# Both chunks of an edge group in one 128-partition tile of the perceptron's middle rows (graph network, one Trainium2 core)

## The chip, the cores and the metric

The kernel runs on one core of one Trainium2 chip. The metric is the device time of one execution in microseconds (us), lower is better. Engines are named as the profile names them: PE is TensorE (PEld its loads of the stationary operand), DVE VectorE, ACT ScalarE, POOL GpSimd, SP SyncE, whose queue issues most transfers.

## The reference

Four graph layers run one after the other over 50,000 nodes of 128 features and 25,000 edges, sorted by destination; each ends in a residual and a layer norm. What the change touches is the weight of each edge in the third layer:

```python
row, col = (edge_index[0], edge_index[1])
edge_feat = jnp.concatenate([x[row], x[col]], axis=-1)      # 256 wide
h = jax.nn.gelu(edge_feat @ mlp_w1 + mlp_b1, approximate=False)   # 64 wide: the middle rows
edge_weight = jax.nn.sigmoid(h @ mlp_w2 + mlp_b2)[:, 0]           # one logit per edge
```

The weights then enter the degree of each node, `deg = segment_sum(ew)`, and the messages of that layer.

## The kernel before

The nodes are cut into 131 groups of 384 rows (`NG`). The edges that end in one group lie in two chunks of 128 edges (`K = 2`, one chunk per half of the group's nodes). The work is a sequence of passes over the 131 groups: a first stage that prepares messages (196 gathers of 128 edges), pass 0 (layer one), pass 1 (layer two), pass 2 (edge weights and degrees), pass 4 (layer three) and passes 5 and 6 (layer four). All data are fp32; TensorE runs one fp32 product as two instructions, so each product of the code below stands twice in the counts of the profile, and each has its own load of the stationary operand. Transposes take one instruction each, bf16 products too.

The order within a pass is written by hand. `run_steps` takes a list of (lag, stage); in step s it calls each stage for group s minus its lag, in the order of the list. Every engine walks its own list, and semaphores (`wait_ge`) tie them together.

In pass 2, TensorE's list is `[(8, degree_sums), (5, logits), (4, hidden), (3, dst_rows), (2, flip_sources)]`:

- `flip_sources` (L1555) transposes the two gathered chunks of source rows into bank 0; ACT copies them to `gT` (L931).
- `dst_rows` (L1565) picks the destination rows out of the group's 384 rows with a 0/1 matrix `sT` that DVE makes: one product of 256 columns and two of 128 (six instructions). ACT copies the result to `xdT` (L935).
- `hidden` (L1573, L1574) multiplies both by the halves of `mlp_w1`: the stationary operand is 128 rows by 64 columns, 256 edges stream past, and the result is 64 partitions by 256 columns of bank 4. ACT takes the Gelu into `hh` (L939).
- `logits` (L1581) has `hh` of one chunk as the stationary operand (64 rows by 128 columns) and `mw2` (64 by 1) as the moving one: two products, one column each.
- `degree_sums` (L1591, L1594) sums three bf16 parts of the edge weights per node with eight small products.

DVE's list in pass 2 is `edge_weight`, `degree_copy`, `edge_rest`, `sT_of`, `edge_mid`, `S_of`, `edge_low`, `factors`. `sT_of` (L1267, L1269) waits until `dst_rows` of two groups before has read its half of the two-deep `sT`; `edge_low` (L1288) releases `degree_sums`. `factors` computes inverse square roots for eight groups at a time and spreads this over seven of every eight steps. POOL gathers the source rows of pass 2 (L830), two gathers per group, eight groups ahead; it waits for `flip_sources`.

The small weights are loaded on SP's queue at the start (L531). Three engines wait for all `NW` of them: POOL ahead of the first gather of the first stage, DVE and PE.

Of the kernel before, what the change touches and what calls it, by code (L numbers as in the profile page):

```python
# [5 lines left out]
def gnn_kernel(nc, x, src, dst, edge_attr, edge_type, rel_w, rel_b, w_self, b_self, ln_g, ln_b,  # L6
# [19 lines left out]
    N, D = x.shape  # L26
# [3 lines left out]
    H = mlp_w1.shape[1]  # L30
# [19 lines left out]
    PARTS = 3  # L50
    NW = 18
    EPS_LN, EPS_Q = 1e-5, 1e-12

    ctx = ExitStack()
    with ctx:
# [46 lines left out]
        w1_sb = sb("w1_sb", [D, D])  # L102
        mw1 = sb("mw1", [D, 2, H])
        mb1 = sb("mb1", [H, 1])
        mw2 = sb("mw2", [H, 1])
        mb2 = sb("mb2", [P, 1])
# [101 lines left out]
        xdT = sb("xdT", [D, 2, GE])  # L208
        hh = sb("hh", [H, 4, K, P])
        th = sb("th", [P, 4, K])  # L210
# [295 lines left out]
        def _(sp):  # L506
# [10 lines left out]
            def row(v):  # L517
# [4 lines left out]
                     (gam[:, :], row(ln_g).to_broadcast((P, D))), (bet[:, :], row(ln_b).to_broadcast((P, D))),  # L522
                     (w1_sb[:, :], w1), (mw1[:, 0, :], mlp_w1[0:D, :]), (mw1[:, 1, :], mlp_w1[D:2 * D, :]),
                     (mb1[:, :], mlp_b1.rearrange("(n a) -> n a", a=1)), (mw2[:, :], mlp_w2),
                     (mb2[:, :], row(mlp_b2).to_broadcast((P, 1))), (cw[:, :], conv_w),
                     (qb[:, :], row(q_emb).to_broadcast((P, D)))]
            loads += [(bias_f[0:1, q, :], row(v)) for q, v in enumerate((b_self, b1, conv_b))]
            loads += [(b_rep[q * R:(q + 1) * R, :], rel_b) for q in range(PARTS)]
            assert len(loads) == NW
            for to, fro in loads:  # L530
                sp.dma_start(to, fro).then_inc(weights_in, 16)  # L531


            sp.wait_ge(consts, 1)
            sp.wait_ge(typ_ready, 1)
            sp.dma_start(typ16[0:1, 0:E].rearrange("a (p c) -> (a p) c", p=EP), typ_b[:, :]).then_inc(typ_out, 16)
# [171 lines left out]
        def _(pool):  # L708
            nc.gpsimd.memset(src_rows[:, 1, :], 0).then_inc(src_pad, 1)
            nc.gpsimd.memset(zero_pad[:, :], 0.0)  # L710
            nc.gpsimd.memset(dst_pad[:, :], -1.0)
            nc.gpsimd.memset(rec_pad[:, :, 0:1], 0)
# [5 lines left out]
            nc.gpsimd.memset(ones_row[:, :], 1.0)  # L718
            nc.gpsimd.memset(ones_col[:, :], 1.0)
            nc.gpsimd.memset(eps_col[:, :], EPS_LN)  # L720
            nc.gpsimd.memset(ew16[:, :, :, PARTS:PARTS + 1], 1.0)
# [116 lines left out]
        def _(act):  # L838
# [31 lines left out]
            def walk():  # L870

                gT1, dT1, hh1, th1 = gT[:, 0, 0, 0:EP], gT[:, 1, 0, 0:EP], hh[:, 0, 0, 0:EP], th[0:EP, 0, 0:1]
                with act.Fori(0, EC) as c:
                    act.wait_ge(one_T, c + 1)
                    nc.scalar.activation(gT1, bank[0][:, 0:EP], ACT.Copy)
                    nc.scalar.activation(dT1, bank[0][:, P:P + EP], ACT.Copy).then_inc(one_Tc, 1)
                    act.wait_ge(one_hid, c + 1)
                    nc.scalar.activation(hh1, bank[4][0:H, 0:EP], ACT.Gelu, bias=mb1[:, 0:1]).then_inc(one_hh, 1)
                    act.wait_ge(one_log, c + 1)
                    nc.scalar.activation(th1, bank[5][0:EP, 0:1], ACT.Tanh, scale=0.5, bias=mb2h[0:EP, 0:1]).then_inc(one_th, 1)  # L880
# [56 lines left out]
            def gelu(g, u, n):  # L937
                act.wait_ge(hp_done.sem, hp_done.at(2, g))
                nc.scalar.activation(flat(hh, u % 4), bank[4][0:H, 0:GE], ACT.Gelu, bias=mb1[:, 0:1]).then_inc(hh_done.sem, 1)  # L939

# [450 lines left out]
        def _(pe):  # L1391
# [44 lines left out]
            def walk(p):  # L1436

                with pe.Fori(0, EC) as c:
                    pe.wait_ge(one_diag, chunk(p, c) + 1)
                    nc.tensor.matmul(bank[1][0:EP, 0:EP], ones_sq, diag_n, start=True, stop=True).then_inc(one_bc, 1)  # L1440
                    if p == 2:
                        pe.wait_ge(one_src, among((1, 2), p, c) * 16 + 16)
                        pe.wait_ge(one_dst, c * 16 + 16)
                        nc.tensor.transpose(bank[0][:, 0:EP], rows_s, ident[0:EP, 0:EP])
                        nc.tensor.transpose(bank[0][:, P:P + EP], rows_d, ident[0:EP, 0:EP]).then_inc(one_T, 1)
                        pe.wait_ge(one_Tc, c + 1)
                        nc.tensor.matmul(bank[4][0:H, 0:EP], mw1[:, 0, :], gT[:, 0, 0, 0:EP], start=True, stop=False)
                        nc.tensor.matmul(bank[4][0:H, 0:EP], mw1[:, 1, :], gT[:, 1, 0, 0:EP], start=False, stop=True).then_inc(one_hid, 1)
                        pe.wait_ge(one_hh, c + 1)
                        nc.tensor.matmul(bank[5][0:EP, 0:1], hh[:, 0, 0, 0:EP], mw2[:, :], start=True, stop=True).then_inc(one_log, 1)  # L1450
                    pe.wait_ge(one_val, chunk(p, c) + 1)
# [116 lines left out]
            def hidden(g, u, n):  # L1568
                pe.wait_ge(Tc_done.sem, Tc_done.at(2, g))
                pe.wait_ge(xdc_done.sem, xdc_done.at(2, g))  # L1570
                if not early(g, 1):
                    pe.wait_ge(hh_done.sem, hh_done.at(2, g - 1))
                nc.tensor.matmul(bank[4][0:H, 0:GE], mw1[:, 0, :], flat(gT, u % 4), start=True, stop=False)  # L1573
                nc.tensor.matmul(bank[4][0:H, 0:GE], mw1[:, 1, :], xdT[:, u % 2, :], start=False, stop=True).then_inc(hp_done.sem, 1)  # L1574

            def logits(g, u, n):
                pe.wait_ge(hh_done.sem, hh_done.at(2, g))
                if not early(g, 1):
                    pe.wait_ge(th_done.sem, th_done.at(2, g - 1))
                for k in range(K):  # L1580
                    ins = nc.tensor.matmul(bank[5][:, k:k + 1], hh[:, u % 4, k, :], mw2[:, :], start=True, stop=True)  # L1581
                ins.then_inc(ep_done.sem, 1)

# [58 lines left out]
```

## Time and profile before

| | |
|---|---|
| three runs | 2838.36, 2838.62, 2840.34 us (median 2838.62) |
| the profiled execution | 2838.47 us, of which the span from first to last instruction is 2836.7 us |
| PE busy | 2484.5 us (88%) |
| DVE busy | 2245.9 us (79%) |
| POOL busy | 1915.5 us (68%) |
| ACT busy | 1482.7 us (52%) |
| granted TensorE clock, mean | 0.975 |
| first stage and pass 0 | about 0 to 1020 us |
| pass 1, pass 2 | about 1025 to 1370 us, 1370 to 1787 us |
| pass 4, pass 5, pass 6 | about 1788 to 2148, 2150 to 2495, 2495 to 2837 us |

A share of busy time is a mean over passes with different limits, so it says little about one pass. The views below are of pass 2, from where it runs evenly: a timeline gives the start and length of instructions (neighbours of one kind merged, with their count), the chain of waits gives the work that ended last, and the windows give busy times of a stretch. The length of a TensorE instruction holds its way through the array, so instructions that follow each other overlap, and what one costs is read from start to start.

### The profile page before, as it was taken

To read this page: it belongs to the slowest core of one execution; us is meant where nothing else is said; L and a number is where in the kernel's file an instruction comes from. 1 tells how busy PE (TensorE), PEld (TensorE's weight loads), DVE (VectorE), ACT (ScalarE), POOL (GpSimd) and SP (SyncE) were. 2 spreads that over 40 slices of the span, in tenths; PEclk is the share of its full clock that TensorE was granted. 3 is DMA by queue.
4 is the path that set the end of the run, shared out by engine and by line. 5 is a ranking of instruction groups with operands and counts; after the bars stand their busy time and mean duration, and the time that the engine had idled before them with its cause. 6 is when DMAs were issued, how large, how long until landed. Compare 5 with 4: busy or idle time off the path is not lost.

```text
span 2836.7 us, 64896 instructions
## 1 busy us (share of the span) xinstructions
PE 2484.5 (88%) x18991; PEld 2191.1 (77%) x18991; DVE 2245.9 (79%) x9800; ACT 1482.7 (52%) x4143; POOL 1915.5 (68%) x1950
## 2 busy tenths in 40 slices
PE   6999999967777759999799999699996888878887
PEld 5889999856666658888577777588886887878887
DVE  7999998559999968888689998688885545467776
ACT  0111111049999967777444444599993111135655
POOL 5555555149999977777566664577775777767776
PEclk9999999989999989999899999899998999999999
DMA  3233332146666648998778888477776989866765
GB/s 97 83 87 91 88 91 80 51 111 168 173 174 168 162 136 250 252 250 252 185 188 185 188 184 164 125 207 204 204 205 205 278 276 280 276 220 208 217 209 180
DMA packets 632838, 507.33 MB, mean 179 GB/s; under 512 B 152106, under 2 KB 605122, under 8 KB 632469
## 3 DMA queue, kind: packets, MB, share of 16 engines
q1 hardware_dynamic: 415980, 288.27, 36.4%
q0 software_dynamic: 48192, 98.93, 15.0%
q10 hardware_dynamic: 168297, 115.75, 13.2%
q8 instruction: 167, 2.74, 0.4%
q14 instruction: 202, 1.65, 0.2%
HBM read 308.85 MB, written 193.82 MB: 177 GB/s over the span
## 4 chain that ended last, share of the span: by engine, by line
PE 27%; ACT 11%; DMA 11%; POOL 7%; issue 6%; DVE 2%; SPq 0%; ACTq 0%; POOLq 0%; DVEq 0%
POOL G L830 7%; PE bank L1565 5%; DMA xh<-hx 5%; ACT o L891 5%; PE bank L1477 4%; ACT r L971 4%; DMA G<-x,rec_tab 3%; PE bank L1573 3%; DMA G<-h,rec_tab 3%; PE bank L1581 2%; PE bank L1473 2%; PE bank L1544 2%; PE bank L1574 2%; PE bank L1492 2%; PE bank L1498 2%
## 5 line engine op out<-in xcount | busy, mean ns | idle before, releaser
L830 POOL DMA_INDIRECT G<-x,rec_tab x786 | 751.0, 955 | 341.2 <-issue 191.2
L1417 PE MATMUL bank<-w_rel,xm 128*128 128x128 f32 x3920 | 493.4, 281 | 0.0
L1477 PE MATMUL bank<-G,S 128*128 128x128 f32 x3144 | 486.3, 278 | 0.0
L1417 PEld LDWEIGHTS bank<-w_rel,xm 128*128 128x128 f32 x3920 | 456.0, 193 | 13.1
L1477 PEld LDWEIGHTS bank<-G,S 128*128 128x128 f32 x3144 | 421.5, 195 | 0.0
L891 ACT ACTIVATE o<-r,nbb,rsb 128x128 f32<-128x128 f32 x786 | 329.5, 483 | 22.2 <-issue 11.3
L830 POOL DMA_INDIRECT G<-x2w,rec_tab x262 | 255.8, 976 | 119.8 <-issue 75.0
L830 POOL DMA_INDIRECT G<-h,rec_tab x262 | 247.3, 944 | 92.4 <-issue 66.5
L1043 DVE SCALAR_TENSOR_TENSOR xm<-typ_bc,bank 128x512 f32<-128x512 bf16 x490 | 296.4, 669 | 0.0
L741 POOL DMA_INDIRECT gat<-in_x_dram,src_c x196 | 210.9, 1076 | 113.3 <-PE bank L1405 53.4
L849 ACT ACTIVATE msum<-bank 128x512 f32<-128x512 f32 x49 | 29.3, 597 | 489.7 <-PE bank L1417 489.7
L908 ACT ACTIVATE yT<-bank 128x384 f32<-128x384 f32 x393 | 213.5, 543 | 135.3 <-PE bank L1498 110.0
L1492 PE MATMUL bank<-S,G 128*128 128x192 f32 x1048 | 217.5, 331 | 50.9 <-DMA xa<-x 23.8
L899 ACT ACTIVATE sdb<-mvb,eps_col 128x3 f32<-128x3 f32 x524 | 177.6, 339 | 132.0 <-DVE mvb L1217 130.0
L1195 DVE TENSOR_SCALAR S<-node_iota,drel_tab,simw_tab 128x192 f32<-128x192 f32 x524 | 220.2, 463 | 0.3 <-DVE S L1374 0.3
L1473 PE MATMUL bank<-xa,half_ident 128*128 128x128 f32 x786 | 161.3, 287 | 64.4 <-DVE S L1195 23.8
L982 ACT ACTIVATE o<-bank 128x384 f32<-128x384 f32 x131 | 64.2, 490 | 281.1 <-PE bank L1477 257.4
L1380 DVE SCALAR_TENSOR_TENSOR hx<-o,xa 128x384 f32<-128x384 f32 x131 | 73.2, 559 | 172.1 <-DMA xh<-hx 153.9
L1492 PEld LDWEIGHTS bank<-S,G 128*128 128x128 f32 x1048 | 166.7, 193 | 52.4 <-issue 29.4
L1473 PE MATMUL bank<-xa,ident 128*128 128x128 f32 x786 | 160.0, 286 | 52.0 <-DMA G<-h,rec_tab 34.4
L891 ACT ACTIVATE o<-hx,nbb,rsb 128x128 f32<-128x128 f32 x393 | 188.5, 671 | 0.0
L1473 PEld LDWEIGHTS bank<-xa,half_ident 128*128 128x128 f32 x786 | 120.1, 193 | 78.7 <-DVE S L1195 41.3
(197 smaller groups left out, 5881.6 us busy)
## 6 DMA issues: line engine op xcount, KB each, us to landing
xa<-x SPq DMA_DIRECT2D x393, 192.0 KB
x<-o SPq DMA_DIRECT2D x262, 192.0 KB
x<-o ACTq DMA_DIRECT2D x131, 192.0 KB
xa<-x ACTq DMA_DIRECT2D x131, 192.0 KB
h<-o ACTq DMA_DIRECT2D x131, 192.0 KB
xh<-hx SPq DMA_DIRECT2D x131, 192.0 KB
xa<-xh SPq DMA_DIRECT2D x131, 192.0 KB
xa<-in_x_dram SPq DMA_DIRECT2D x130, 192.0 KB
```

Source lines behind the costliest of these rows:

```text
L741: pool.indirect_dma_start(gat[:, n % GRING, :], None, x, bass.IndirectOffsetOnAxis(ap=src_c[:, n:n + 1], axis=0)).then_inc(gat_in[n % GRIN ...
L830: pool.indirect_dma_start(G[:, u, k, 0:W if p == 4 else D], None, ps["gather"], bass.IndirectOffsetOnAxis(ap=rec_tab[:, g, k, 0:1], axis=0 ...
L891: ins = nc.scalar.activation(o[:, u % 4, j, :], source(u)[:, j, :], ACT.Identity, scale=rsb[:, u % 4, j:j + 1], bias=nbb[:, u % 4, j:j + 1])
L899: nc.scalar.activation(to[:, u % 4, :], m[:, u % 4, :, 1], ACT.Sqrt, bias=eps_col[:, 0:1]).then_inc(done.sem, 1)
L908: nc.scalar.activation(flat(yT, u % 4), bank[u % 2][:, 0:J * D], ACT.Copy).then_inc(Tc_done.sem, 1)
L1043: ins = nc.vector.scalar_tensor_tensor(out=xm[:, b % 2, r_, :], in0=typ_bc[:, b % 2, :], scalar=float(r_), in1=bank[b % 2][:, :], op0=ALU. ...
L1195: ins = nc.vector.tensor_scalar(to, node_iota[:, :, :], cell(drel_tab, g, k), w, ALU.is_equal, op)
L1417: ins = nc.tensor.matmul(to, xm[:, b % 2, r_, c * MC:(c + 1) * MC], w_rel[:, r_ * D:(r_ + 1) * D], start=False, stop=(r_ == R - 1))
L1473: nc.tensor.matmul(bj(u % 4)[:, j, :], half_ident[:, :] if p == 5 else ident[:, :], xa[:, u, j, :], start=True, stop=False)
L1477: ins = nc.tensor.matmul(bj(u % 4)[:, j, :], tile_S(u, k)[:, j, :], G[:, u, k, 0:D], start=False, stop=(k == K - 1))
L1492: nc.tensor.matmul(own_half(bj(u % 2), k), G[:, u, k, 0:D], tight_S(u, k), start=(k == 0), stop=False)
L1565: ins = nc.tensor.matmul(bank[3][:, k0 * P:k1 * P], xa[:, u, j, :], sT[:, u % 2, j, k0 * P:k1 * P], start=(j == 1), stop=(j == J - 1))
```

## The change

The stationary operand of `hidden` becomes 128 columns wide: `mw1z` holds the 64 columns of `mlp_w1` between two blocks of 64 zero columns, and a window of 128 columns begins either at the first or at the second block. With it, chunk 0 lands in partitions 0 to 63 and chunk 1 in partitions 64 to 127 of the same 128 columns of bank 4; four products add up in one bank, each with 128 edges. `hh` is then 128 partitions by 128 columns, the Gelu runs on that, and `mw2` is 128 by 2, block diagonal, so that one product gives both columns of logits. Two more weight loads and three more memsets stand at the start; the two loads of `mw2` go behind the wait for POOL's first memsets.

```diff
-    NW = 18
+    NW = 20
-        mw1 = sb("mw1", [D, 2, H])
-        mb1 = sb("mb1", [H, 1])
-        mw2 = sb("mw2", [H, 1])
+        mw1z = sb("mw1z", [D, 2, 3 * H])
+        mb1 = sb("mb1", [K * H, 1])
+        mw2 = sb("mw2", [K * H, K])
-        hh = sb("hh", [H, 4, K, P])
+        hh = sb("hh", [K * H, 4, P])
...
-                     (mb1[:, :], mlp_b1.rearrange("(n a) -> n a", a=1)), (mw2[:, :], mlp_w2),
+                     (mb1[0:H, :], mlp_b1.rearrange("(n a) -> n a", a=1)), (mb1[H:K * H, :], mlp_b1.rearrange("(n a) -> n a", a=1)),
...
             sp.wait_ge(consts, 1)
+            for k in range(K):
+                sp.dma_start(mw2[k * H:(k + 1) * H, k:k + 1], mlp_w2).then_inc(weights_in, 16)
...
+            nc.gpsimd.memset(mw2[:, :], 0.0)
...
+            for side in (0, 2):
+                nc.gpsimd.memset(mw1z[:, :, side * H:(side + 1) * H], 0.0)
...
-                nc.scalar.activation(flat(hh, u % 4), bank[4][0:H, 0:GE], ACT.Gelu, bias=mb1[:, 0:1]).then_inc(hh_done.sem, 1)
+                nc.scalar.activation(hh[:, u % 4, :], bank[4][0:K * H, 0:P], ACT.Gelu, bias=mb1[:, 0:1]).then_inc(hh_done.sem, 1)
...
-                nc.tensor.matmul(bank[4][0:H, 0:GE], mw1[:, 0, :], flat(gT, u % 4), start=True, stop=False)
-                nc.tensor.matmul(bank[4][0:H, 0:GE], mw1[:, 1, :], xdT[:, u % 2, :], start=False, stop=True).then_inc(hp_done.sem, 1)
+                for k in range(K):
+                    nc.tensor.matmul(bank[4][0:K * H, 0:P], mw1z[:, 0, (1 - k) * H:(3 - k) * H], gT[:, u % 4, k, :], start=(k == 0), stop=False)
+                for k in range(K):
+                    ins = nc.tensor.matmul(bank[4][0:K * H, 0:P], mw1z[:, 1, (1 - k) * H:(3 - k) * H], xdT[:, u % 2, k * P:(k + 1) * P],
+                                           start=False, stop=(k == K - 1))
+                ins.then_inc(hp_done.sem, 1)
...
-                for k in range(K):
-                    ins = nc.tensor.matmul(bank[5][:, k:k + 1], hh[:, u % 4, k, :], mw2[:, :], start=True, stop=True)
-                ins.then_inc(ep_done.sem, 1)
+                nc.tensor.matmul(bank[5][:, 0:K], hh[:, u % 4, :], mw2[:, :], start=True, stop=True).then_inc(ep_done.sem, 1)
```

What is left out is the same change in `walk`, a branch for edges that don't fit in the chunks, which this input doesn't take.

TensorE in an even step of pass 2, before (out<-stationary,moving by name, then result partitions x columns; an fp32 product counts once here):

```order
L1591 MATMUL bank<-ew,S 128x4 x6
L1594 MATMUL bank<-ew,S 128x4 x2
L1581 MATMUL bank<-mw,hh 128x1 x2
L1573 MATMUL bank<-gT,mw 64x256
L1574 MATMUL bank<-xdT,mw 64x256
L1565 MATMUL bank<-sT,xa 128x256
L1565 MATMUL bank<-sT,xa 128x128 x2
L1555 MATMUL bank<-ident,G 128x128 x2
```

and now (the lines have moved by 6 to 9):

```order
L1599 MATMUL bank<-ew,S 128x4 x6
L1602 MATMUL bank<-ew,S 128x4 x2
L1590 MATMUL bank<-mw,hh 128x2
L1580 MATMUL bank<-gT,mw1z 128x128 x2
L1582 MATMUL bank<-xdT,mw1z 128x128 x2
L1571 MATMUL bank<-sT,xa 128x256
L1571 MATMUL bank<-sT,xa 128x128 x2
L1561 MATMUL bank<-ident,G 128x128 x2
```

The order of the stages stays. The two products with 64 result partitions and 256 columns have become four of 128 by 128, and the two logit products one; every product of the step now has 128 result partitions.

SP's queue among the weight loads at the start, before:

```order
L531 DMA mw<-in_L_gnn_mlp_w_dram 128x64 x2
L531 DMA mb<-in_L_gnn_mlp_b_dram 64x1
L531 DMA mw<-in_L_gnn_mlp_w_dram 64x1
L531 DMA mb<-in_L_gnn_mlp_b_dram 128x1
L531 DMA cw<-in_L_gnn_conv_w_dram 128x128
L531 DMA qb<-in_L_gnn_question_emb_dram 128x128
L531 DMA bias_f<-in_L_gnn_b_self_dram 1x128
L531 DMA bias_f<-in_L_gnn_b_dram 1x128
L531 DMA bias_f<-in_L_gnn_conv_b_dram 1x128
L531 DMA b_rep<-in_L_gnn_relation_bias_dram 10x128 x3
L536 DMA typ<-typ_b 125x200
```

and now:

```order
L532 DMA mw1z<-in_L_gnn_mlp_w_dram 128x64 x2
L532 DMA mb<-in_L_gnn_mlp_b_dram 64x1 x2
L532 DMA mb<-in_L_gnn_mlp_b_dram 128x1
L532 DMA cw<-in_L_gnn_conv_w_dram 128x128
L532 DMA qb<-in_L_gnn_question_emb_dram 128x128
L532 DMA bias_f<-in_L_gnn_b_self_dram 1x128
L532 DMA bias_f<-in_L_gnn_b_dram 1x128
L532 DMA bias_f<-in_L_gnn_conv_b_dram 1x128
L532 DMA b_rep<-in_L_gnn_relation_bias_dram 10x128 x3
L537 DMA mw<-in_L_gnn_mlp_w_dram 64x1 x2
L539 DMA typ<-typ_b 125x200
```

One load more of `mb1` has taken the place of the load of `mw2`, and two loads of `mw2` now stand behind `b_rep`, which was the last weight, and ahead of the `typ` stores.

## Rows read from the trace of the kernel before

**Rows 1.** Windows: stretch, length, busy us by engine (instructions), clock, DMA share, GB/s.
```profile
1400.00:1770.00 370.00, 370.00 (x2952) 291.49 (x2952) 331.38 (x1871) 170.81 (x492) 225.85 (x239) 1.00 0.85 184
...
1052.00:1077.00 25.00, 25.00 (x174) 21.93 (x174) 21.44 (x112) 18.76 (x52) 18.94 (x20) 1.00 0.90 249
```

**Rows 2.** Chain of waits, pass 2: start us, length us, what.
```profile
1397.04 1.07 PE bank L1565 x6
...
1773.45 1.07 PE bank L1565 x6
```

**Rows 3.** Timeline of TensorE, one step of pass 2: start us, length us, what.
```profile
1576.11 0.60 PE L1581 MATMUL bank<-mw,hh 64*128 64x1 f32 x4
1576.64 0.65 PE L1573 MATMUL bank<-gT,mw 128*64 128x256 f32 x2
1577.12 0.59 PE L1574 MATMUL bank<-xdT,mw 128*64 128x256 f32 x2
1577.65 1.14 PE L1565 MATMUL bank<-sT,xa 128*128 128x256 f32 x6
1578.63 0.38 PE L1555 MATMUL bank<-ident,G 128*128 128x128 f32 x2
1578.85 0.29 PE L1591 MATMUL bank<-ew,S 128*128 128x4 bf16 x6
1579.00 0.19 PE L1594 MATMUL bank<-ew,S 128*128 128x4 bf16 x2
1579.12 0.27 PE L1581 MATMUL bank<-mw,hh 64*128 64x1 f32 x1
```

**Rows 4.** The same timeline in narrow windows: single products beside the shape changes.
```profile
1576.46 0.25 PE L1581 MATMUL bank<-mw,hh 64*128 64x1 f32 x1
...
1577.34 0.38 PE L1574 MATMUL bank<-xdT,mw 128*64 128x256 f32 x1
...
1578.18 0.61 PE L1565 MATMUL bank<-sT,xa 128*128 128x128 f32 x4
```

**Rows 5.** Waits from 1400 to 1770 us: total us, times, longest us.
```profile
ACT hh L939 <- PE bank L1574: 90.9, 122, 0.7
...
POOL G L830 <- PE bank L1555: 79.9, 99, 2.0
...
PEld bank L1565 <- issue: 45.8, 119, 0.4
...
DVE S L1267 <- PE bank L1565: 27.6, 65, 0.8
```

**Rows 6.** Timeline of VectorE, pass 2: one step, and one step without a wait.
```profile
1512.17 0.17 DVE L1275 TENSOR_SCALAR ew<-th 128x2 bf16<-128x2 f32 x1
...
1512.45 0.16 DVE L1280 TENSOR_TENSOR ew_rest<-ew_tab,ew 128x2 f32<-128x2 f32 x1
1512.65 0.48 DVE L1267 TENSOR_SCALAR S<-dst_bc,rec_tab 128x128 bf16<-128x128 f32 x2
...
1515.20 0.17 DVE L1275 TENSOR_SCALAR ew<-th 128x2 bf16<-128x2 f32 x1
...
1587.95 0.16 DVE L1280 TENSOR_TENSOR ew_rest<-ew_tab,ew 128x2 f32<-128x2 f32 x1
1588.04 0.48 DVE L1267 TENSOR_SCALAR S<-dst_bc,rec_tab 128x128 bf16<-128x128 f32 x2
```

**Rows 7.** Timeline of GpSimd, pass 1: every second gather.
```profile
1052.26 0.95 POOL L830 DMA_INDIRECT G<-x,rec_tab  x1 [0.30 <-PE bank L1498]
...
1054.77 0.94 POOL L830 DMA_INDIRECT G<-x,rec_tab  x1 [0.30 <-PE bank L1498]
```

**Rows 8.** Timeline, the start of the kernel.
```profile
9.69 0.58 SPq L531 DMA_DIRECT2D mw<-in_L_gnn_mlp_w_dram  x1
...
12.80 1.02 SPq L531 DMA_DIRECT2D b_rep<-L_gnn_relation_bias_dram  x3
...
15.81 1.15 POOL L741 DMA_INDIRECT gat<-in_x_dram,src_c  x1 [9.45 <-DMA b_rep<-L_gnn_relation_bias_dram]
```

More of the change, by code:

```diff
@@ L522, in _ @@
                      (gam[:, :], row(ln_g).to_broadcast((P, D))), (bet[:, :], row(ln_b).to_broadcast((P, D))),
-                     (w1_sb[:, :], w1), (mw1[:, 0, :], mlp_w1[0:D, :]), (mw1[:, 1, :], mlp_w1[D:2 * D, :]),
-                     (mb1[:, :], mlp_b1.rearrange("(n a) -> n a", a=1)), (mw2[:, :], mlp_w2),
+                     (w1_sb[:, :], w1), (mw1z[:, 0, H:2 * H], mlp_w1[0:D, :]), (mw1z[:, 1, H:2 * H], mlp_w1[D:2 * D, :]),
+                     (mb1[0:H, :], mlp_b1.rearrange("(n a) -> n a", a=1)), (mb1[H:K * H, :], mlp_b1.rearrange("(n a) -> n a", a=1)),
                      (mb2[:, :], row(mlp_b2).to_broadcast((P, 1))), (cw[:, :], conv_w),
@@ L528, in _ @@
             loads += [(b_rep[q * R:(q + 1) * R, :], rel_b) for q in range(PARTS)]
-            assert len(loads) == NW
+            assert len(loads) + K == NW
             for to, fro in loads:
@@ L870, in walk @@
             def walk():
-                gT1, dT1, hh1, th1 = gT[:, 0, 0, 0:EP], gT[:, 1, 0, 0:EP], hh[:, 0, 0, 0:EP], th[0:EP, 0, 0:1]
+                gT1, dT1, hh1, th1 = gT[:, 0, 0, 0:EP], gT[:, 1, 0, 0:EP], hh[0:H, 0, 0:EP], th[0:EP, 0, 0:1]
                 with act.Fori(0, EC) as c:
@@ L877, in walk @@
                     act.wait_ge(one_hid, c + 1)
-                    nc.scalar.activation(hh1, bank[4][0:H, 0:EP], ACT.Gelu, bias=mb1[:, 0:1]).then_inc(one_hh, 1)
+                    nc.scalar.activation(hh1, bank[4][0:H, 0:EP], ACT.Gelu, bias=mb1[0:H, 0:1]).then_inc(one_hh, 1)
                     act.wait_ge(one_log, c + 1)
@@ L1446, in walk @@
                         pe.wait_ge(one_Tc, c + 1)
-                        nc.tensor.matmul(bank[4][0:H, 0:EP], mw1[:, 0, :], gT[:, 0, 0, 0:EP], start=True, stop=False)
-                        nc.tensor.matmul(bank[4][0:H, 0:EP], mw1[:, 1, :], gT[:, 1, 0, 0:EP], start=False, stop=True).then_inc(one_hid, 1)
+                        nc.tensor.matmul(bank[4][0:H, 0:EP], mw1z[:, 0, H:2 * H], gT[:, 0, 0, 0:EP], start=True, stop=False)
+                        nc.tensor.matmul(bank[4][0:H, 0:EP], mw1z[:, 1, H:2 * H], gT[:, 1, 0, 0:EP], start=False, stop=True).then_inc(one_hid, 1)
                         pe.wait_ge(one_hh, c + 1)
-                        nc.tensor.matmul(bank[5][0:EP, 0:1], hh[:, 0, 0, 0:EP], mw2[:, :], start=True, stop=True).then_inc(one_log, 1)
+                        nc.tensor.matmul(bank[5][0:EP, 0:1], hh[0:H, 0, 0:EP], mw2[0:H, 0:1], start=True, stop=True).then_inc(one_log, 1)
                     pe.wait_ge(one_val, chunk(p, c) + 1)
```

## The prediction

> **What bounds the kernel now.** I read the windows first, to see which engine is full in the part of the program that the change touches. From 1400 to 1770 us, the even part of pass 2, TensorE is busy for all 370 us at a granted clock of 1.00, DVE for 331.38 us, ACT for less than half and POOL for 225.85 us [rows 1]. The chain of waits then says whether a full TensorE is also the one that sets the pace. It is: the chain stays on TensorE, and its `dst_rows` piece returns from 1397.04 to 1773.45 us, 125 steps apart [rows 2], so a step takes 376.41 / 125 = 3.011 us. The timeline of TensorE [rows 3] splits such a step, from start to start: eight bf16 products 0.025 us apart (0.175 to the start of the last one), 0.095 to the first logit product, logits 0.53, the two halves of `hidden` 0.48 and 0.53, `dst_rows` 0.98, transposes 0.22. That is 3.01 us.
>
> In these numbers something doesn't fit the work. Single products [rows 3, 4] show what each costs when nothing is in the way: 256 fp32 columns take 0.22 us (1577.12 to 1577.34), 128 columns with a load of 128 stationary columns 0.1125 (1578.18 to 1578.63, four of them), a one-column product behind such a load 0.117 (1576.11 to 1576.46, three of them). But wherever the shape of the stationary operand changes, TensorE loses time. From the last logit product (64 rows) to `hidden` (64 columns) 0.18 us pass instead of 0.11, and the first half of `hidden` takes 0.48 instead of 0.44. From the last `hidden` product to the first of `dst_rows` it is 0.31 instead of 0.22 (1577.34 to 1577.65), and the first two of `dst_rows` take 0.53 instead of 0.44 (1577.65 to 1578.18). Together this is about 0.29 us of every step. The waits show the same place from the loads' side: the load for `dst_rows` stands idle for 45.8 us, 119 times, with nothing that it waits for [rows 5].
>
> **The change, part by part.** *Logits:* four instructions become two. A product with a full 128 x 128 fp32 load and two columns isn't in the trace; below it lies the bf16 product of four columns (0.025), above it the fp32 one of one column (0.117). It is nearest to the latter, since its load is the same 128 fp32 columns, and I take 0.11: 0.22 us in place of 0.53. The step into it, 0.095 before, becomes 0.11, as the load has no long product to hide under.
>
> *Hidden:* four instructions of 256 columns become eight of 128 columns with 128 stationary columns. The same number of columns stream by; zeros cost as much as weights. The nearest row is the four `dst_rows` products, 0.1125 each; the bounds are 0.11 (half of 0.22) and 0.22 (load and stream one after the other). I take 0.11: 0.88 us in place of 1.01.
>
> *Dst_rows* isn't edited, but now follows products of its own shape: 2 x 0.22 + 4 x 0.11 = 0.88 in place of 0.98. Transposes (0.22) and bf16 products stay.
>
> TensorE's step is then 0.175 + 0.11 + 0.22 + 0.88 + 0.88 + 0.22 = 2.49 us, and 2.49 + 0.29 = 2.78 if the losses at the changes of shape should stay although the shapes have gone.
>
> *Gelu:* 128 x 128 in place of 64 x 256 on ACT, which waits for `hidden` for 90.9 us [rows 5]; it gets shorter if anything, and I cost it at nothing, under TensorE's step. If that cover went, it would be late for the logits of the next step only, which start long after it.
>
> **What is late next.** At 2.49 us TensorE isn't the slowest any more. POOL needs 2.51 us for the two gathers of a group where it sets the pace, in pass 1 (1052.26 to 1054.77) [rows 7]; in pass 2 it idles 79.9 us for the transposes [rows 5]. DVE is slower still. Its busy time is 331.38 us over 370 / 3.011 = 122.9 steps, 2.70 us a step [rows 1]. From the other side, its wait for `dst_rows` (L1267) sums to 27.6 us [rows 5], and (370 - 27.6) / 122.9 = 2.79. The truth lies between, since the wait is counted only from the end of L1280 on. A step with three chained factor operations goes from 1512.17 to 1515.20, 3.03 us, with 0.20 us from L1280 to L1267; where nothing is waited for, 0.09 us is enough [rows 6]. So 0.11 us is lost, of which the idle view sees 0.04, because L1280 itself runs 0.16. With 0.07 us more in each step, DVE needs (370 - 27.6 - 122.9 x 0.07) / 122.9 = 2.72 us in the mean, some 2.92 in the heaviest steps and less where no factors are due. TensorE will wait for DVE (for `edge_low`, at `degree_sums`) in the heavy steps.
>
> **The sum.** 125 steps at 3.011 - 2.72 = 0.29 us give 36.4 us; the few steps at the end, where the pipeline runs empty, perhaps 1 us more. The start gives back a little: the last weight was `b_rep`, three loads from 12.80 on, and POOL's first gather at 15.81 waits for it. Now two `mw2` loads follow, each about 0.6 us of SP's queue, as the one at 9.69 was [rows 8]. That is 1.2 us (between 0, if something later hides it, and 2.5) for POOL, DVE and PE, and for the `typ` stores behind. The memsets lie in POOL's 9.45 us of idle time there [rows 8]. So 2838.47 (the profiled execution, which lies 0.15 us under the median of the runs) - 36.4 - 1.0 + 1.2 = **2802 us**. With DVE at 2.70 and 2.79 the same sum gives 2800 and 2811.
>
> **Rivals.**
> *The losses at the changes of shape stay* (they belong to waits or to fp32, not to shapes). TensorE's step is 2.78 and bounds again: 125 x 0.23 = 28.8 us, about 2810. Against it: the transposes pass to bf16, another type but the same shape, with 0.22 us for two, so no loss. The Trainium skill (TensorEngine Tiling (Array Packing), Key Properties) says that a change of tiling mode drains TensorE. By that rule they go; the gaps of [rows 4] agree, and I give this rival 0.07.
>
> *Transfers bound it.* The DMA share in the window is 0.85, and 0.90 in pass 1, where POOL was the slowest [rows 1]. If 0.90 were all there is, the step could not fall under 3.011 x 0.85 / 0.90 = 2.84: 125 x 0.17 = 21 us, about 2817. Against it: no wait of the five engines in the even part names a landing. Chance 0.07.
>
> *Slower: the new loads aren't hidden.* If a 128-column load could not run under the product before it, each of the eight `hidden` products would cost its load and its stream, 0.22 us, so 0.88 us more: a step of 3.37, and 2838.5 + 125 x 0.36 + 1.2 = about 2885. It decides from five such loads on, as 5 x 0.11 is more than the 0.52 us gained. Against it: the four `dst_rows` products of 128 columns have such loads and start 0.1125 apart [rows 4]. The Trainium skill (TensorE: Matmul & The Clock Gate, Part 3) says that loads overlap running products only when the row groups differ, which here they don't. By that rule this rival is what happens; the trace disagrees with its 0.1125 us, and I give it 0.03.
>
> *Nothing moves in pass 2* (the step is held by something that I take for TensorE's work), and the start costs its 1.2 us: about 2840, chance 0.03.
>
> **How the numbers follow.** The forecast, DVE as the bound of pass 2, has 0.80 and reaches from 2797 to 2812 by its bounds. The range to be given, **2795 to 2816**, takes in the first rival and a few us by which the starts of the next passes may fall otherwise. What this kernel's measurement can tell from no change is about 0.2%, 5.7 us. Forecast and first two rivals are faster by more than that (0.94), the third is slower (0.03), the last the same (0.03).
>
> **What would show it.** In the profile after: the chain of pass 2 moves from TensorE to DVE; `hidden` is eight instructions about 0.11 us apart; the load for `dst_rows` no longer idles without cause; DVE no longer waits for `dst_rows`; steps are uneven, some 2.9 us in the heaviest and less where no factors are due; the first gather starts near 17 us. Wrong would be: an even step at or above 2.78 us with TensorE full, `hidden` products 0.2 us apart, or a wait for a landing in pass 2.

## The result, and the profile after

The change makes the kernel faster, by a third of what was forecast. Beside the kernel before on one chip, the median of seven runs is **2826.25 us** (2821.85 to 2831.67) against 2838.62 (2836.42 to 2841.28): a ratio of 0.995, interval [0.994, 0.996]. The profiled execution took 2827.43 us, 11.0 less than that of before.

Where the 11 us come from can be read from the first and last transposes of pass 2. One line's view, before (L1555) and after (L1561):

```profile
L1555 PE MATMUL bank<-ident,G x262: 272/273/475, 1380.2 to 1771.5; 128*128 128x128 f32 x131
L1561 PE MATMUL bank<-ident,G x262: 272/273/472, 1384.0 to 1760.5; 128*128 128x128 f32 x131
```

The last pair begins at 1760.3, so pass 2 runs for 376.3 us; before it was 391.1 (1380.2 to 1771.3). That is 14.8 us won. All that lies ahead of pass 2 has become 3.8 us longer, and from the last transposes to the end it is 1065.4 us in both. -14.8 + 3.8 = -11.0.

TensorE does what was predicted. Its timeline, one step of pass 2 in which it waits for nothing (start us, length us, what):

```profile
1578.10 0.30 PE L1599 MATMUL bank<-ew,S 128*128 128x4 bf16 x6 [0.22 <-issue]
1578.26 0.19 PE L1602 MATMUL bank<-ew,S 128*128 128x4 bf16 x2
1578.31 0.36 PE L1590 MATMUL bank<-mw,hh 128*128 128x2 f32 x2
1578.54 0.69 PE L1580 MATMUL bank<-gT,mw1z 128*128 128x128 f32 x4
1579.07 0.61 PE L1582 MATMUL bank<-xdT,mw1z 128*128 128x128 f32 x4
1579.51 1.04 PE L1571 MATMUL bank<-sT,xa 128*128 128x256 f32 x6
1580.39 0.38 PE L1561 MATMUL bank<-ident,G 128*128 128x128 f32 x2
1580.61 0.29 PE L1599 MATMUL bank<-ew,S 128*128 128x4 bf16 x6
```

From 1578.10 to 1580.61 it is 2.51 us where [rows 3] had 3.01. The logits take 0.23 (0.53 before), `hidden` 0.53 + 0.44 = 0.97 (1.01), `dst_rows` 0.88 (0.98), the transposes 0.22.

DVE then sets the pace, but not all the time. In the windows (stretch, length, busy us of PE, PEld, DVE, ACT, POOL with their instructions, clock, DMA share, GB/s) it is nearly full in the first 100 us, and after that neither DVE nor TensorE is:

```profile
1400.00:1500.00 100.00, 96.17 (x969) 89.82 (x967) 97.30 (x544) 48.12 (x150) 76.06 (x79) 1.00 0.89 210
1500.00:1600.00 100.00, 92.09 (x895) 85.01 (x893) 92.53 (x531) 43.73 (x137) 67.78 (x71) 0.97 0.87 195
1600.00:1700.00 100.00, 90.21 (x880) 83.32 (x880) 90.91 (x520) 43.27 (x135) 64.77 (x68) 0.98 0.87 191
```

The starts of the transposes give the steps. Of the last 125 steps, 115 take 2.724 us in the mean, and ten take 3.4 to 7.5, 49.8 us together. At 2.724 those ten would have taken 27.2: the stalls cost some 22.5 us. The chain of waits (start us, length us, what) shows what a stall is:

```profile
1543.97 8.89 DMA dst_bc<-dst_row
1552.88 0.48 DVE S L1273 x2
1553.37 0.65 DVE sT L1275 x3
...
1556.61 1.71 PE bank L1571 x6
...
1576.79 0.89 PE bank L1571 x6
...
1577.91 0.72 SPq L651
...
1582.68 2.29 SPq L651
...
1589.34 1.78 SPq L664
```

A load of `dst_bc` (the destination numbers of a chunk, spread to 128 partitions, from which DVE makes `sT` and its bf16 partner) takes 8.89 us to land, and DVE waits for it. Later the chain is on SP's queue itself: the issue of one `dst_bc` load (L651) takes up to 2.29 us, that of the copy of x2's rows into the table of the next layer (`copy_rows`, L664) 1.78. In [rows 2] no such piece stood between the `dst_rows` pieces. One line's view, DVE's first reader of `dst_bc`, says how long it waited in all (us, times), after:

```profile
  DMA dst_bc<-dst_row: 24.4, 13
  PE bank L1571: 8.5, 14
```

and before (L1267):

```profile
  PE bank L1565: 33.6, 71
  DMA dst_bc<-dst_row: 9.8, 2
```

Most of the wait for TensorE has gone, as forecast, and a wait for a landing has come. Some 10 of the 24.4 us are the start of the pass, so DVE's waits for landings are not all of the 22.5 us. Behind some stalls the granted clock of TensorE fell from the upper of its two levels, 2.4 GHz, to the lower, 1.2 GHz. Its mean from 1400 to 1760 us (after, then before):

```profile
1400.00:1760.00 360.00, 331.48 (x3222) 307.99 (x3220) 331.16 (x1880) 159.39 (x496) 231.41 (x242) 0.97 0.87 192
1400.00:1760.00 360.00, 360.00 (x2875) 283.60 (x2874) 322.67 (x1822) 166.22 (x479) 225.85 (x239) 1.00 0.85 186
```

The missing 0.03 of 360 us is some 20 us at the lower level, which make TensorE's work up to 10 us longer (an estimate, half of the 20). How much of the stalls' cost this is was not measured.

The waits of [rows 5], now from 1400 to 1750 us:

```profile
ACT hh L945 <- PE bank L1582: 86.0, 117, 1.7
...
PEld bank L1599 <- DVE ew L1294: 40.8, 58, 3.1
...
DVE S L1273 <- DMA dst_bc<-dst_row: 14.6, 11, 2.6
```

The load for `dst_rows`, 45.8 us idle without a cause before, has left the list. And SP's queue has lost its spare time. Its own waits from 1400 to 1745 us, before:

```profile
SPq L661 <- DMA xa<-x: 56.3, 38, 4.4
SPq L636 <- PE bank L1565: 7.5, 8, 2.0
```

and after:

```profile
SPq L664 <- DMA xa<-x: 22.8, 14, 3.7
```

The start, third, has become longer by more than the sum had (timeline):

```profile
12.84 1.02 SPq L532 DMA_DIRECT2D b_rep<-L_gnn_relation_bias_dram  x3
13.91 1.12 SPq L537 DMA_DIRECT2D mw<-in_L_gnn_mlp_w_dram  x2
17.69 1.16 POOL L747 DMA_INDIRECT gat<-in_x_dram,src_c  x1 [11.02 <-DMA mw<-in_L_gnn_mlp_w_dram]
```

The first gather starts at 17.69 instead of 15.81 [rows 8], now released by the last `mw2` load.

### The profile page after: what moved, and what is told of

The parts are those of the page before. It is cut to its first block, busy times and chain, and to the rows that moved or that the text cites. A ratio compares the mean times of both kernels' runs of the same rounds, so it can differ in the third digit from the quotient of the medians.

```text
span 2825.7 us, 65424 instructions
## 1 busy us (share of the span) xinstructions
PE 2447.2 (87%) x19253; PEld 2211.2 (78%) x19253; DVE 2249.7 (80%) x9800; ACT 1470.0 (52%) x4143; POOL 1917.0 (68%) x1953
## 4 chain that ended last, share of the span: by engine, by line
DMA 14%; ACT 11%; PE 11%; issue 7%; POOL 7%; DVE 7%; SPq 6%; POOLq 0%; DVEq 0%; ACTq 0%
DMA xh<-hx 9%; POOL G L836 7%; ACT o L897 5%; ACT r L977 4%; SPq L651 3%; DMA G<-h,rec_tab 3%; PE bank L1483 2%; ACT yT L914 2%; PE bank L1550 2%; PE bank L1498 2%; SPq L664 2%; PE bank L1504 2%; PE bank L1479 1%; DVE hx L1386 1%; DVE S L1201 1%
```

## The experiments

Three theories stood after the result. **Queue:** SP's queue, which issues the `dst_bc` loads, the copies and the column stores, is backed up. **Engines:** the 16 DMA engines together can't move a step's bytes in 2.72 us. **Uneven steps:** DVE's heavy steps cost more than its light ones give back.

The runs were made on four chips, each beside the kernel before; which chip the result comes from is not known. Times of different chips are compared only where the text says so. The change itself did not run on chip 1. Pass 2 is from the first transposes to the last; "late" is what DVE's first reader of `dst_bc` waited for it (some 10 us of it, in one or two waits, are the start of the pass in every run); share and GB/s are the windows' from 1400 to 1700 us. These come from the one profiled execution, which can lie some us from the median: that of e1_dinv_on_act took 2839.06 us, the least of its twelve.

| chip, run | us | ratio, interval | pass 2 | late, us (times) | share, GB/s |
|---|---|---|---|---|---|
| 1, before | 2860.09 | | | | |
| 1, e1_dinv_on_act | 2848.84 | 0.996 [0.994, 0.998] | 388.8 | 9.7 (2) | 0.89, 190 |
| 1, e3_copy_on_act | 2832.16 | 0.990 [0.988, 0.992] | 374.4 | 9.5 (1) | 0.89, 197 |
| 1, e4_even_factors | 2858.63 | 0.998 [0.997, 1.000] | 396.9 | 44.1 (28) | 0.84, 185 |
| 1, e5_mw2_apart | 2853.97 | 0.998 [0.996, 0.999] | 398.7 | 42.6 (26) | 0.87, 185 |
| 2, before | 2856.62 | | | | |
| 2, e0_change | 2850.20 | 0.998 [0.997, 0.999] | 388.2 | 35.8 (27) | 0.86, 189 |
| 2, e6_no_dst_rows | 2812.63 | 0.984 [0.983, 0.986] | 353.2 | 10.9 (2) | 0.73, 161 |
| 2, e9_before_no_dst | 2847.05 | 0.997 [0.995, 0.998] | 390.2 | 9.9 (2) | 0.66, 145 |
| 2, e8_copy_act_even_apart | 2819.75 | 0.988 [0.987, 0.990] | 364.4 | 10.2 (2) | 0.90, 201 |
| 3, before | 2845.01 | | | | |
| 3, e12_one_row | 2809.88 | 0.988 [0.986, 0.990] | 355.4 | 10.4 (2) | 0.74, 160 |
| 3, e7_no_dst_even | 2803.81 | 0.986 [0.984, 0.989] | 352.4 | 8.9 (2) | 0.72, 161 |
| 4, before | 2852.74 | | | | |
| 4, e14_change_again | 2843.27 | 0.997 [0.995, 0.998] | 386.9 | 35.0 (25) | 0.88, 191 |
| 4, e13_third_xa | 2816.99 | 0.988 [0.986, 0.990] | 361.0 | 15.0 (6) | 0.80, 156 |
| 4, e15_copy_on_act_again | 2823.42 | 0.990 [0.988, 0.992] | 368.6 | 11.3 (4) | 0.90, 198 |
| 4, e16_best_again | 2826.29 | 0.992 [0.990, 0.993] | 371.1 | 9.6 (2) | 0.89, 198 |

### Do the transfers take back the gain?

The `dst_bc` loads are left out after the first eight groups, in the change and in the kernel before:

```diff
-                    if p == 0 or p in DROW_PASSES:
+                    if p == 0 or (p in DROW_PASSES and g < RING):
...
-                    dve.wait_ge(side_in[u], side_count(p, u, n))
+                    dve.wait_ge(side_in[u], side_count(p, u, 0))
```

> The changed kernel without the dst_bc loads after the first eight groups (the slots keep the rows of those groups, so the destination rows and the counts of edges with the same destination come out wrong). All instructions of the compute engines stay. It takes 256 packets of 512 bytes a group off the DMA engines and two issues a group off SP's queue. Theory T (transfers and SP's queue hold the step above what DVE needs): no stalls, steps of 2.53 to 3.0 us with a mean of 2.70 to 2.78, pass 2 some 355 to 362 us from first to last flip, and 28 to 38 us under the kernel before on the same chip. If DVE or something else made the stalls, pass 2 stays at 375 to 400 us.

> The kernel before the change, with the same dst_bc loads left out as in the run without destination rows of the changed kernel (same outputs go wrong). TensorE bounds its pass 2 with 3.01 us a step, whatever the transfers do: the time stays within 4 us of the kernel before. The difference between this run and the changed kernel without the loads is then what the change is worth where transfers don't bind: 30 to 38 us by the forecast's step of 2.72.

The change itself on the same chip:

> The changed kernel itself, on the chip of the three others, since chips differ in their transfers (the kernel before took 2839 us on one and 2860 on another). Against the kernel before of the same chip: ratio 0.993 to 0.999, pass 2 at 2.85 to 3.05 us a step with stalls for dst_bc.

The windows of the three from 1400 to 1700 us, e6_no_dst_rows:

```profile
1400.00:1700.00 300.00, 287.26 (x2877) 266.73 (x2875) 290.33 (x1670) 142.22 (x443) 218.94 (x228) 1.00 0.73 161
```

e9_before_no_dst:

```profile
1400.00:1700.00 300.00, 300.00 (x2386) 235.90 (x2387) 266.51 (x1508) 138.49 (x399) 203.05 (x207) 1.00 0.66 145
```

e0_change:

```profile
1400.00:1700.00 300.00, 270.06 (x2625) 250.73 (x2624) 268.61 (x1524) 129.65 (x404) 200.63 (x210) 0.97 0.86 189
```

Without the loads no step of the change is over 3.3 us, and the last 125 take 2.719 us in the mean, the 2.72 of the forecast; DVE is busy for 290.33 of 300 us. The kernel before gains nothing from the same removal in pass 2: its step stays 3.011. Its whole time is 9.6 us under that of the kernel before all the same, where at most 4 were expected. The kernel before has no trace from this chip, so where the 9.6 us lie is open. With the transfers out of the way the change is worth 2847.05 - 2812.63 = 34.4 us, 37.0 in pass 2. With them, pass 2 of the change is 388.2 - 353.2 = 35.0 us longer on this chip. The terms for TensorE and DVE came out as forecast; the `dst_bc` loads, with what they take of SP's queue and of the DMA engines, took the gain back.

### Uneven steps

The nine chained operations of the inverse square root are spread two to a step over five steps, where three steps had three each. First in the change as it is:

```diff
-                elif step < 3 + NEWTON:
-                    link(nc.vector.tensor_tensor(out=nt_a, in0=nt_y, in1=nt_y, op=ALU.mult))
...
+                    for q in range((step - 3) * 2, min((step - 2) * 2, 3 * NEWTON)):
+                        if q % 3 == 0:
+                            link(nc.vector.tensor_tensor(out=nt_a, in0=nt_y, in1=nt_y, op=ALU.mult))
...
-            STEPS = 4 + NEWTON
+            STEPS = 5 + NEWTON
```

> The changed kernel, with the factor operations of DVE spread over eight steps, at most two chained ones in each, in place of three Newton steps with three chained operations and one step with none. The arithmetic is the same. Rival V (uneven steps): the steps of 2.9 to 3.0 us and those of 2.53 both become about 2.7, and the time falls by 0.05 to 0.1 us a step, 6 to 12 us, to 2814 to 2820. Theory Q alone: the stalls for dst_bc stay where SP's queue sets the mean, and the time falls by less than 4 us, 2822 to 2828.

It gained nothing: pass 2 took 396.9 us, as in e5_mw2_apart (398.7) on the same chip, which leaves pass 2 as the change has it. Then where the transfers don't bind:

> The changed kernel without the dst_bc loads after the first eight groups (sT is built from stale rows), with the factor operations of DVE spread over all eight steps instead of seven, at most two chained ones in a step. It tests whether the uneven load of VectorE costs anything once transfers don't bind. If the mean of VectorE's work sets the pace: 2.70 to 2.72 us a step, as in the run without the loads, pass 2 near 353 us. If heavy steps cost more than light ones give back (queues between the engines too short to level them): the mean falls toward 2.6 us, pass 2 near 340 us, some 13 us faster than without the loads alone.

352.4 us against 353.2 and 355.4 in the other runs that take `dst_bc`'s volume away, and 2.715 us a step against 2.719: heavy and light steps level out. DVE's mean sets the pace, and the theory of uneven steps falls. (The three runs are from two chips.)

### Queue or engines?

Each `dst_bc` load keeps its place in SP's queue but writes one partition:

```diff
+                                rows = P if g < RING else 1
-                                sp.dma_start(dst_bc[:, u, k * P:(k + 1) * P], dst_row[0:1, bass.ds(e0, P)].to_broadcast((P, P))).then_inc(side_in[u], 16)
+                                sp.dma_start(dst_bc[0:rows, u, k * P:(k + 1) * P], dst_row[0:1, bass.ds(e0, P)].to_broadcast((rows, P))).then_inc(side_in[u], 16)
```

> The changed kernel, where after the first eight groups of pass 2 each dst_bc load writes one partition instead of 128 (the same number of transfers on SP's queue, with their waits and semaphores; 0.5 KB instead of 64 KB each; sT is then built from stale rows). It tells the number of issues on SP's queue from the volume that they move. If what the 16 DMA engines have to move is the limit: as without these loads, pass 2 near 353 us, no step over 3.4 us, some 36 us faster than the change on the same chip, and the copies behind them issued in about 0.4 us. If it is the queue's own work (so many issues of 0.4 to 0.5 us, and the waits in front of them): pass 2 stays near 385 us, with late landings of dst_bc.

Pass 2 took 355.4 us, so the number of loads isn't what costs. But the run doesn't separate the two theories as cleanly as it was meant to: with one partition an issue takes 0.228 us in the median instead of 0.46 to 0.51 in the traces of the change, so that SP's queue was relieved too. The next run takes as many bytes off ACT's queue and leaves SP's as it is:

```diff
+                rows = P if g < RING else P // 3
-                act.dma_start(xa[:, u, :, :], by_tile(x2[cut(g, GN), :])).then_inc(xa_in[u], 16)
+                act.dma_start(xa[0:rows, u, :, :], by_tile(x2[cut(g, GN), :])[0:rows]).then_inc(xa_in[u], 16)
```

> The changed kernel, where after the first eight groups of pass 2 the load of the group's own rows (xa, on ACT's queue) brings 42 of 128 partitions: 129 KB less in each step, as much as the two dst_bc loads of a step write (128 KB), but on the other queue; SP's queue keeps all its transfers (the stale rest of xa is multiplied in its place). If the limit is what the 16 DMA engines move in all: as much relief as where dst_bc wrote one partition, pass 2 near 355 us, no late dst_bc, some 35 us faster than the change on the same chip. If the limit is what stands on SP's own queue: pass 2 stays where the change has it on this chip (between 376 and 388 us), with dst_bc landing late. Part of both: in between.

and beside it on the same chip the change itself:

> The change itself, for the comparison on the same chip: pass 2 between 376 and 389 us, 0.2 to 0.5% faster than the kernel before.

The wait of DVE's first reader for `dst_bc`, e13_third_xa:

```profile
  DMA dst_bc<-dst_row: 15.0, 6
```

e14_change_again:

```profile
  DMA dst_bc<-dst_row: 35.0, 25
```

Bytes taken off ACT's queue make SP's loads land in time: pass 2 falls from 386.9 to 361.0 us, 25.9 us, where leaving out `dst_bc` gave 35.0 on chip 2. SP's list is as it was, so what all queues move together has a large part in the lateness: the share is 0.80 with 156 GB/s here and 0.88 with 191 in the change. The run doesn't clear SP's queue, whose copies were issued faster too (0.58 us in the median, 0.95 in the change), while its `dst_bc` issues hardly were (0.43 and 0.46). In the change a step took 386.9 / 130 = 2.98 us, so it moves about 191 x 2.98 = 569 KB (an estimate), and at 2.72 us it would need 209 GB/s, a rate that the result's trace had only in its first 100 us (210). That 209 GB/s is out of reach is not shown by this: pass 1, with other transfers, had 249 [rows 1].

The same bytes from another queue: `copy_rows` is moved from SP's list to ACT's.

```diff
-                    run_steps(sp, [(5, copy_rows), (0, load), (26, dinv_column(0)), (28, dinv_column(1)), (30, dinv_column(2))])
+                    run_steps(sp, [(0, load), (26, dinv_column(0)), (28, dinv_column(1)), (30, dinv_column(2))])
...
-            run_steps(act, [(5, edge_tanh), (4, gelu), (3, xdT_copy), (2, gT_copy), (5, load_ahead)])
+            run_steps(act, [(5, edge_tanh), (4, gelu), (3, xdT_copy), (2, gT_copy), (3, copy_rows), (5, load_ahead)])
```

> The changed kernel, with the copies of every second group's rows into x2w (192 KB each) issued on ACT's queue, behind the copy of xdT, in place of SP's queue. The same bytes move. Theory Q: SP no longer waits for a landing nor for its own backlog of 384 pieces, DVE's waits for dst_bc go nearly to nothing, 2800 to 2812. Rival E: 2822 to 2830. A cost of its own: ACT issues one more transfer every second step, 0.4 us, and if that issue blocks for longer, ACT's copies come late and TensorE waits for xdT; then up to 2830.

> The run with the copy of x2 rows on ACT's queue again, beside the change on the same chip. If all DMA engines together are the limit, the same bytes from another queue change little: pass 2 within 4 us of the change. If SP's queue is: pass 2 some 15 to 25 us shorter than the change (the first run of this edit had 374.4 us, the change on another chip 388.2).

On the same chip as the change, pass 2 falls from 386.9 to 368.6 us: 18.3, the size that the queue theory gave. The bytes of a step are the same, but the engines are kept busier (198 GB/s at a share of 0.90, 191 at 0.88 in the change). The waits of e15_copy_on_act_again from 1400 to 1700 us show the price:

```profile
ACT th L945 <- DMA x2w<-xa: 34.4, 20, 3.7
ACT th L945 <- issue: 34.2, 30, 2.4
```

Now ACT waits for the landing of copies, before it loads into their buffer, and stands at issues, and TensorE waits for late Gelus. The Trainium skill (DMA: Bandwidth & Descriptors, Rules for kernel authors) says that spreading transfers over SP, ACT and GpSimd doesn't help bandwidth and only saves issue time. The run doesn't contradict it: the rate rose only from 191 to 198 GB/s, and the copies' issues that left SP's queue took 53 us from 1400 to 1700 us in the change, more than the 18.3 us gained. What the run adds is where the issue time counts: a copy in SP's queue stands ahead of the next `dst_bc` loads, and with it gone DVE's waits for them fall from 35.0 to 11.3 us.

The small column stores moved to ACT's queue in the same way instead:

```diff
-                    run_steps(sp, [(5, copy_rows), (0, load), (26, dinv_column(0)), (28, dinv_column(1)), (30, dinv_column(2))])
+                    run_steps(sp, [(5, copy_rows), (0, load)])
...
-            run_steps(act, [(5, edge_tanh), (4, gelu), (3, xdT_copy), (2, gT_copy), (5, load_ahead)])
+            run_steps(act, [(5, edge_tanh), (4, gelu), (3, xdT_copy), (2, gT_copy), (5, load_ahead), (20, dinv_column(0)), (22, dinv_column(1)), (24, dinv_column(2))])
```

> The changed kernel, with the stores of the inverse root column (three per eight groups, 1024 pieces of 4 bytes each) issued on ACT's queue in place of SP's. The bytes and packets that the DMA engines move are the same. Theory Q (SP's queue has become the bound of pass 2: its issues take up to 2.3 us when its transfers back up, and the dst_bc loads behind them come late): the waits of DVE for dst_bc (24.4 us in 13 waits after the change) fall under 8 us, and the time falls by 8 to 20 us against the change, to 2806 to 2818. Rival E (the DMA engines as a whole are full, at a share of 0.87 to 0.89): nothing moves, 2822 to 2830. Rival V (VectorE's uneven steps make most of the shortfall): 2822 to 2828, and the stalls stay.

DVE's waits for `dst_bc` went (9.7 us in 2), and `hh` came late instead, as ACT stood at issues for 103.9 us from 1400 to 1700 us; pass 2 took 388.8 us. Moving a blockage is not enough: the copy, 96 KB in the mean step, was worth moving, the stores of 4 KB were not.

### The start, and a better version

`mw2` is loaded on a semaphore of its own, for which TensorE alone waits, ahead of pass 1:

```diff
-            for k in range(K):
-                sp.dma_start(mw2[k * H:(k + 1) * H, k:k + 1], mlp_w2).then_inc(weights_in, 16)
...
+            for k in range(K):
+                sp.dma_start(mw2[k * H:(k + 1) * H, k:k + 1], mlp_w2).then_inc(mw2_in, 16)
             sp.wait_ge(bias_cut_done, 1)
```

> The changed kernel, with the two loads of mw2 taken out of the count that POOL, DVE and PE wait for, on a semaphore of their own that PE waits for ahead of pass 0, and issued behind the typ stores. If the later start is what the two loads cost (the first gather went from 15.81 to 17.69 us), it goes back to about 15.8, and the time falls by 1.9 us; if the 5 us by which pass 1 starts later all hang on it, by 5; if the start is hidden by something later, by nothing. Against the change: 2821 to 2826.

The first gather is back at 16.2 us; what that is worth is lost in the scatter of pass 2 on that chip. Then the three edits together, copy on ACT, even factors and `mw2` apart:

> The changed kernel with three edits together: copies of rows into x2w issued on ACT, the factor operations spread evenly over eight steps, mw2 on a semaphore of its own. It should be the fastest so far: a ratio to the kernel before of 0.986 to 0.990. Theory T: even factors add little to the copies' gain (under 4 us), since transfers still bound; theory V (uneven steps): they add 6 to 10 us.

> The version with the copy on ACT's queue, even factor steps and mw2 on a semaphore of its own, beside the change on the same chip: pass 2 near 364 us, 25 to 32 us faster than the change, 1.0 to 1.2% faster than the kernel before.

Both beat the kernel before and the change, but so does the copy on ACT alone: 0.990 in both its runs, between the 0.988 and 0.992 of the three edits. On chip 4 the three edits gained 2843.27 - 2826.29 = 17.0 us over the change, where 25 to 32 were expected. Pass 2 began at 1382.8 us there, and at 1384.0, 1384.4 and 1385.9 in the three runs with `mw2` in its place; on chip 1 three such runs lie from 1383.2 to 1387.4, and the one with `mw2` apart at 1383.3. So no gain of 1 or 2 us from the start can be told. The edit that counts is the copy: 2843.27 - 2823.42 = 19.9 us over the change, on the same chip.

### Do changes of shape cost what was said?

A product that is used by nothing, of one moving column, is put between `hidden` and `dst_rows`, with 64 stationary columns, and as a control with 128:

```diff
+                nc.tensor.matmul(bank[6][0:H, 0:1], mw1z[:, 1, H:2 * H], xdT[:, u % 2, 0:1], start=True, stop=True)
```

> The changed kernel with one product more in each step of pass 2, between the hidden and the dst_rows products: 64 stationary columns, one moving column, into a bank that this pass doesn't use (two fp32 instructions; the result is not used). The prediction said that TensorE loses time where the number of stationary columns changes (about 0.2 us in a step for the way from 128 to 64 columns and back). By that theory a step in which only TensorE sets the pace, 2.53 us in the change, becomes 2.53 + 0.22 for the product + about 0.2 to 0.25 for the two changes of shape = 2.95 to 3.0 us, and more than the control with 128 columns by 0.2 us or more. The rival (the losses in the kernel before belonged to waits or to fp32, not to the shape): 2.75 us, the same as the control within 0.03.

> The control of the run with 64 columns: the same additional product with 128 stationary columns, so no change of shape. Both theories expect 2.53 + 0.22 = 2.75 us for a step in which TensorE sets the pace, with the neighbours spaced as before (0.11 us a product).

Timeline of TensorE, e10_dummy_64:

```profile
1484.96 0.61 PE L1582 MATMUL bank<-xdT,mw1z 128*128 128x128 f32 x4
1485.50 0.28 PE L1585 MATMUL bank<-xdT,mw1z 128*64 128x1 f32 x2
1485.71 1.14 PE L1571 MATMUL bank<-sT,xa 128*128 128x256 f32 x6
1486.69 0.38 PE L1561 MATMUL bank<-ident,G 128*128 128x128 f32 x2
```

e11_dummy_128:

```profile
1484.96 0.61 PE L1582 MATMUL bank<-xdT,mw1z 128*128 128x128 f32 x4
1485.40 0.28 PE L1585 MATMUL bank<-xdT,mw1z 128*128 128x1 f32 x2
1485.55 1.12 PE L1571 MATMUL bank<-sT,xa 128*128 128x256 f32 x6
1486.51 0.38 PE L1561 MATMUL bank<-ident,G 128*128 128x128 f32 x2
```

A step in which TensorE sets the pace takes 2.93 us with 64 columns and 2.75 with 128. The way into the narrow product is 0.54 us instead of 0.44, the way out 0.21 instead of 0.15, and `dst_rows` 0.98 instead of 0.96: 0.18 for one change and back, a little less than the 0.2 expected. So this loss belongs to the shape. A smaller one doesn't: behind the one-column product `dst_rows` takes 0.96 us instead of 0.88 with 128 stationary columns too. One execution each, on chip 3: 2848.63 and 2832.46 us, pass 2 394.0 and 377.8. The control has 0.22 us more work in each step and a pass 2 within what the change had on three other chips (376.3 to 388.2), because TensorE isn't what it waits for.

## Why the prediction was wrong, point by point

- **The step that failed** is in the rivals: "Transfers bound it", set aside with "no wait of the five engines in the even part names a landing" and a chance of 0.07, so that the sum has the transfers at nothing. The sentence was true of the kernel before, but it says only that every landing came in time for a step of 3.011 us. It doesn't say how much sooner it could come. The rival's own reading said it: a step's bytes, 184 GB/s x 3.011 us [rows 1, 2], ask at 2.72 us for 204 GB/s in the mean, at a share of 0.94 if it grew in proportion (0.85 x 3.011 / 2.72), above the 0.90 of pass 1. SP's own waits would not have said it: 56.3 + 7.5 us of 345 before are 0.56 us a step, more than the 0.29 that each step was to lose. They were used up because the issues themselves grew, `dst_bc` from 0.40 to 0.51 us in the median and the copies from 0.41 to 1.11.
- **Its size.** The rival's 2817 us assumed that the engines get to a share of 0.90, as in pass 1. In pass 2 the change stopped at 0.86 to 0.88, with landings late for single groups: in the result's trace the last 125 steps took 363.0 us, a mean of 2.904, not 2.84.
- **"125 x 0.29"** held in 115 steps (2.724 us, forecast 2.72) and was given back in ten stalls of 22.5 us together. The run without the loads has the whole term. The 2.72 is right in part by luck: DVE's busy time, 2.70 us a step before, is 290.33 x 2.719 / 300 = 2.63 there, and the rest is idle time between its instructions.
- **TensorE's step of 2.49 us** measured 2.51 to 2.53. The logits have 0.23 for the 0.22, `hidden` 0.97 for the 0.88 (its second product starts 0.19 after the first instead of 0.11), `dst_rows` 0.88 as said. Most of the 0.29 us lost at changes of shape went, and e10_dummy_64 shows for 0.18 us that such a loss belongs to the shape. The Trainium skill (TensorEngine Tiling (Array Packing), Key Properties) says that a change of tiling mode drains TensorE; the 0.18 us agree.
- **The rival "not hidden"** is out: eight `hidden` products in 0.97 us. The Trainium skill's rule for it (TensorE: Matmul & The Clock Gate, Part 3), that a load overlaps a running product only where the row groups differ, is at odds with this trace: full loads of the same rows, 0.11 us apart.
- **The start's 1.2 us** were 1.9 at the first gather (17.69 - 15.81): the issues took 1.12, as said, and the last landing came later after its issue than that of `b_rep` had. At pass 2 it was 3.8 us in the profiled execution, but that can't be put down to the change: runs with the same code up to there differ by as much (1383.2 to 1387.4 us on chip 1), and on chip 2 e9_before_no_dst, with the start of the kernel before, and the change both reach pass 2 at 1385.4.
- **What would show it:** the move of the chain to DVE came true between the stalls; the last of the signs of error named, "a wait for a landing in pass 2", is what happened.

What stays open is how the 35 us divide between the engines and the queue. Fewer bytes on ACT's queue gave 25.9 us and a change of queue alone 18.3, both on chip 4; together they are more than the 35.0 of chip 2, so they are not two separate parts.

## What to carry to other kernels

When a step is to become shorter, divide its bytes by the new length and compare the rate with what the trace has reached with the same transfers; a landing that nobody waits for today shows no slack. Read the issuing queue's own waits as well: they are its spare time only as long as its issues keep their length, and here the issues grew. A queue in which a copy stands ahead of a load that the next step needs delays that load when the spare time is gone. A run that leaves a transfer out, in the kernel before and in the change, shows whether the transfers have taken a gain back.

## What the runs showed of the hardware

- An issue on SP's queue was longer with more to write and in runs with fuller queues: `dst_bc` 0.228 us in the median for one partition, 0.40 before and 0.51 after for 128, in the result's trace at most 2.29; `copy_rows` 0.41 before, 1.11 after, and 0.40 again where `dst_bc` wrote one partition.
- Behind some stalls the clock of TensorE fell: the mean granted clock is 0.57 in the windows behind two of them, so it stood at 1.2 GHz for most of each, where the kernel before has 1.00 (2.4 GHz) in the same stretches. TensorE had stood idle for 2.26 us until 1554.86 ahead of the first, and for 1.88 us until 1595.67 ahead of the second. `dst_rows` takes 1.71 us at the lower clock (1556.61 in the chain above) instead of 0.89.

```profile
1556.00:1560.00 4.00, 4.00 (x27) 3.76 (x27) 3.15 (x19) 1.40 (x4) 0.47 (x1) 0.57 0.88 186
1597.00:1601.00 4.00, 4.00 (x28) 3.76 (x27) 3.47 (x20) 1.40 (x4) 0.80 (x1) 0.57 0.77 204
```

- The same kernel before has medians of 2845.01, 2852.74, 2856.62 and 2860.09 us on four chips, 0.5% apart, and 2838.62 beside the result; the change gains 0.2 and 0.3% on two of the four and 0.5% in the result. Pass 2 of the change took 376.3 us in the result's trace and 388.2 and 386.9 on the two chips, at 198, 189 and 191 GB/s; the steps under 3.3 us are the same in all (2.724, 2.727 and 2.713 us in the mean). What differs is how often landings come late (13, 27 and 25 waits of DVE's first reader); why is not shown.
